# A macaron block (MoE, attention, MoE) on one core: fp16 products for the q, k and v projections, and a new order of the work around both expert stages

**Profile.** One profiled execution on the slowest core, in us unless ns is written; L12 is line 12 of the kernel. 1 busy time (PEld: TensorE's weight loads), 2 busy tenths in 40 slices (PEclk: granted clock), 3 DMA queues, 4 the chain that ended last, 5 costly groups with the idle time before them and its releaser, 6 DMA issues.

```text
span 665.6 us, 11142 instructions
## 1 busy us (share of the span) xinstructions
PE 553.4 (83%) x3716; PEld 368.1 (55%) x3716; DVE 479.8 (72%) x1013; ACT 229.7 (35%) x457; POOL 322.7 (48%) x296
## 2 busy tenths in 40 slices
PE   1586787849999999809779999989979999999970
PEld 1243333327777777505538576544457777777520
DVE  3889899767777777659887653739927777777498
ACT  1335665253333233103515252443332333332120
POOL 0364354566777776402240303035487777776360
PEclk9988997969999999958998999999989999999985
DMA  9875700144454521083300000110036355420099
GB/s 326 308 288 203 299 1 1 46 113 154 147 170 145 179 97 33 2 315 96 95 32 33 33 33 4 61 65 0 1 94 192 135 176 158 153 96 17 17 389 352
DMA packets 35554, 84.15 MB, mean 126 GB/s; under 512 B 8618, under 2 KB 8746, under 8 KB 34352
## 3 DMA queue, kind: packets, MB, share of 16 engines
q0 software_dynamic: 15040, 33.60, 15.9%
q1 hardware_dynamic: 13408, 37.13, 15.4%
q10 hardware_dynamic: 7056, 12.74, 5.0%
HBM read 61.92 MB, written 37.22 MB: 149 GB/s over the span
## 4 chain that ended last, share of the span: by engine, by line
PE 58%; DVE 26%; issue 6%; ACT 3%; DMA 3%; POOL 3%; ACTq 0%; DVEq 0%; POOLq 0%; SPq 0%
PE bank L641 13%; PE bank L875 6%; PE bank L876 6%; PE bank L879 6%; PE bank L856 6%; DVE x L966 4%; DVE w L983 4%; DVE x L964 4%; PE bank L894 3%; DVE st L992 3%; PE bank L775 2%; PE bank L817 2%; PE bank L809 2%; PE bank L782 2%; PE bank L650 2%
## 5 line engine op out<-in xcount | busy, mean ns | idle before, releaser
L382 POOL DMA_INDIRECT y_d<-xT,sidx x94 | 95.1, 1012 | 59.2 <-DVE xT L1238 54.5
L376 POOL DMA_INDIRECT work<-xn_d,gidx x94 | 97.6, 1038 | 32.1 <-issue 26.3
L875 PE MATMUL bank<-w,xT 128*128 x376 | 88.8, 276 | 0.0
L876 PE MATMUL bank<-w,xT 128*128 x376 | 88.7, 276 | 0.0
L569 ACT ACTIVATE xT<-bank 128x128 f32<-128x128 f32 x94 | 26.1, 278 | 169.8 <-PE bank L879 169.8
L351 POOL TENSOR_TENSOR rstd<-veps,mhalf 128x4 f32<-128x4 f32 x12 | 13.4, 1120 | 145.7 <-DVE veps L1001 145.7
L641 PE MATMUL bank<-xT,sw 128*128 128x512 f16 x336 | 79.0, 393 | 4.4 <-ACT shared L494 2.2
L1217 DVE TENSOR_TENSOR xT<-xT,bank 128x128 f32<-128x128 f32 x94 | 27.1, 288 | 76.1 <-ACT xT L569 76.1
L641 PE MATMUL bank<-w,work 128*128 x282 | 76.2, 379 | 0.0
L1229 DVE TENSOR_TENSOR xT<-bank,xT 128x512 f16<-128x512 f32 x94 | 63.9, 681 | 10.4 <-ACT xT L575 10.4
L1238 DVE COPY xT<-bank 128x512 f32<-128x512 f32 x94 | 64.0, 681 | 0.9 <-PE bank L641 0.9
(11 more groups left out here) (183 smaller groups left out, 1106.8 us busy)
## 6 DMA issues: line engine op xcount, KB each, us to landing
xT<-y_d SPq DMA_DIRECT2D x16, 512.0 KB, 6.6
w<-w_in SPq DMA_DIRECT2D x7, 1024.0 KB, 6.8
xn_d<-xn ACTq DMA_DIRECT2D x20, 256.0 KB, 2.0
work<-y_d SPq DMA_DIRECT2D x10, 512.0 KB, 7.1
x<-x_in SPq DMA_DIRECT2D x4, 1024.0 KB, 12.7
out<-x ACTq DMA_DIRECT2D x16, 256.0 KB, 5.4
w<-w_in SPq DMA_DIRECT2D x1, 3584.0 KB, 11.7
xn_d<-work ACTq DMA_DIRECT2D x12, 256.0 KB, 2.3
```

The lines of the kernel that those rows point to most:

```text
L376: pool.indirect_dma_start(xg[:, s, :], None, xn_d[l][:, :], bass.IndirectOffsetOnAxis(ap=gidx[:, b:b + 1], axis=0), bounds_check=last_toke ...
L382: pool.indirect_dma_start(y_d[l][:, :], bass.IndirectOffsetOnAxis(ap=sidx[:, b:b + 1], axis=0), yo[:, s, :], None, bounds_check=last_resul ...
L875: pe.matmul(o, xgT[:, r, c, 0, :], weights(c, 0), start=False, stop=False)
L876: pe.matmul(o, xgT[:, r, c, 0, :], weights(c, 1), start=False, stop=False)
```

**Old kernel.**

| | before |
|---|---|
| median of 3 runs | 670.16 us |
| profiled execution: time / span | 667.51 us / 665.6 us |
| TensorE matmul (PE) busy | 553.4 us, 83% of the span |
| VectorE (DVE) busy | 479.8 us, 72% |
| GpSimd (POOL) busy | 322.7 us, 48% |
| ScalarE (ACT) busy | 229.7 us, 35% |
| chain that ended last, by engine | PE 58%, DVE 26%, issue 6%, ACT, DMA and POOL 3% each |
| q and k matmuls (L775, fp32, 64 records) | 28.2 us busy |
| v matmuls (L782 fp32, 128 records; bias L784, 16) | 18.1 and 3.7 us busy |

**Task.**

```python
x = x + 0.5 * ffn(layernorm(x))
x = x + attn(layernorm(x))
x = x + 0.5 * ffn(layernorm(x))

# attn: one head of 128
q, k, v = split(x @ Wqkv + bqkv)             # Wqkv is 512 x 384
out = softmax(q @ k.T / sqrt(128)) @ v @ Wo + bo
# ffn: 16 experts of 512 -> 128 -> 512, each token takes two of them
scores = softmax(x @ router_w + router_b) + router_bias
idx = top2 of scores, within the best two of four groups of experts
y = sum over the two of score * expert(x)    # (silu(x@w1+b1) * (x@w2+b2)) @ w3 + b3
z = shared(x)                                # the same form, 512 -> 256 -> 512
return y + z
```

**Patch.**

- q, k and v are each the sum of three fp16 products; `Wqkv` is loaded raw into a part of `xT` and split into halves during blocks 8 to 14 of the first experts stage, and every transposed tile of the attention gets a low part on VectorE. The bias of v goes through `Wo` once, by one matmul, and is added to the output bias.
- The first attention group's statistics are aggregated for three tiles first, then for the fourth.
- The first four tiles of `x` are loaded one by one.
- In layer 1 the shared expert of groups 1 and 3 alone stands ahead of the experts; that of groups 2 and 0 stands behind them. The table of slots follows at once, and GpSimd starts the gathers itself. A tile of groups 2 and 0 waits for its own shared result only.
- The last four rows of layer 1 are transposed together behind the first gate product, and the router's exponential comes between the second and third activation of that shared part.
- Experts' results stand in `shared` instead of `xT`; six places, not eight, take the results of layer 1, and the sync engine's queue stores the output, in turn with these loads.

```diff
-        wqkv = work[:, 0:1536].rearrange("p (c n) -> p c n", c=KC)
+        wqkv = work[:, 0:1536].bitcast(F16).rearrange("p (c v n) -> p c v n", c=KC, v=2)
+        raw_wqkv = xT[:, 2, :, :].rearrange("p c n -> p (c n)")[:, 0:1536].rearrange("p (c n) -> p c n", c=KC)
+        SPLIT_AT = [8, 10, 12, 14]
...
-        ex2 = xT[:, 2, :, :].rearrange("p c n -> p (c n)")
...
-        yo = ex2[:, :].rearrange("p (s n) -> p s n", s=RING)
+        yo = shared[:, :].rearrange("p (s n) -> p s n", s=RING)
...
-        BEFORE = [G, G - 1]
+        BEFORE = [G, G - 2]
...
-        YIN_AT = [0, 1, 2, 3, 6, 7, 4, 5] + [0, 1, 6, 7] * 2 + [2, 6, 7, 8, 9, 10, 11, 12] * 2
+        LAST = [2, 6, 7, 10, 11, 12]
+        YIN_AT = [0, 1, 2, 3, 6, 7, 4, 5] + [0, 1, 6, 7] * 2 + [LAST[n % len(LAST)] for n in range(NT)]
...
+                    if l == 0:
+                        sp.wait_ge(wqlo_s, KC)
...
-            sp.dma_start(x[:, 0:GT, :], xv[:, 0:GT, :]).then_inc(x_s[0], 16)
+            for i in range(GT):
+                sp.dma_start(x[:, i, :], xv[:, i, :]).then_inc(x0_s[i], 16)
...
             sp.wait_ge(eid_s, 1)
-            sp.dma_start(wqkv, wqkv_in).then_inc(attw_s, 16)
+            sp.wait_ge(zc_s, NT)
+            sp.dma_start(raw_wqkv, wqkv_in).then_inc(wqkv_s, 16)
             sp.dma_start(wo, wo_in).then_inc(attw_s, 16)
-            for l in range(2):
-                for t in range(NT):
-                    load_results(l, t)
+            for t in range(NT):
+                load_results(0, t)
+            for m in range(len(LAST)):
+                load_results(1, m)
+            for m, t in enumerate(TILES[1]):
+                sp.wait_ge(comb_s, NT + m + 1)
+                sp.dma_start(out[t * P:(t + 1) * P, :], x[:, t, :]).then_inc(out_s, 16)
+                if m + len(LAST) < NT:
+                    load_results(1, m + len(LAST))
+            sp.wait_ge(out_s, 16 * NT)
...
-            pool.wait_ge(bo_in_s, 16)
-            rsqrt(STAT_ORDER.index(("a", 0)))
+            n = STAT_ORDER.index(("a", 0))
+            pool.wait_ge(var3_s, 1)
+            pool.tensor_tensor(rstd[:, n, 0:GT - 1], veps[:, n, 0:GT - 1], mhalf[:, 0:GT - 1], ALU.pow).then_inc(rstd3_s, 1)
+            pool.wait_ge(var_s, n + 1)
+            pool.tensor_tensor(rstd[:, n, GT - 1:], veps[:, n, GT - 1:], mhalf[:, GT - 1:], ALU.pow).then_inc(rstd_s, 1)
+            pool.wait_ge(bva_s, 1)
...
             for g in TURN[1][:BEFORE[1]]:
                 shared_part(1, g)
+            rows_ready(1)
+            for b in range(RING):
+                gather(1, b)
             experts(1)
...
-            last_rows = [[("f1", 3, 0)], [("f1", 3, 1), ("f1", 3, 2)], [("f1", 3, 3)], []]
+            last_rows = [[("f1", 3, i) for i in range(GT)], [], [], []]
...
+                        if m == 0 and u == l * G + BEFORE[l]:
+                            for s in range(RING):
+                                act.wait_ge(put_s[s], ring_base(l + 1, s))
...
+                    if l and m == 1 and u == G:
+                        router_exp(l)
                     if m == 2:
                         high_part(0)
                     if m < 2 * SF - 1:
                         spread(m)
                 high_part(1)
-                if between:
-                    between(l)
...
+                    if l == 0 and b in SPLIT_AT:
+                        act.wait_ge(wqkv_s, 16)
+                        c = SPLIT_AT.index(b)
+                        nc.scalar.activation(wqkv[:, c, 0, :], raw_wqkv[:, c, :], ACT.Copy, scale=WS).then_inc(wqhi_s, 1)
...
-                        if u == 2 * G - 1 and i == 0:
-                            pe.wait_ge(yo_s, 2 * NB)
+                        if u == l * G + BEFORE[l] and i == 0:
+                            pe.wait_ge(yo_s, (l + 1) * NB)
...
-                src = xT[:, XT_SLOT["a", g], :, :]
+                src = halves_of("a", g)
                 if n == 0:
-                    pe.wait_ge(trc_s, TR_AT["a", g, GT - 1] + 1)
+                    pe.wait_ge(trlo_s, lows(TR_AT["a", g, GT - 1]))
+                    if g == 0:
+                        pe.wait_ge(wqlo_s, KC)
                     if g:
                         pe.wait_ge(exp_s, g * GT)
                 if n < 2:
                     for c in range(KC):
-                        ins = pe.matmul(bank[3 + n][:, :], wqkv[:, c, n * HD:(n + 1) * HD], src[:, c, :], start=(c == 0), stop=(c == KC - 1))
+                        ins = product(bank[3 + n][:, :], lambda v: wqkv[:, c, v, n * HD:(n + 1) * HD], lambda v: src[:, c, v, :],
+                                      c == 0, c == KC - 1)
                     ins.then_inc(qkv_s, 1)
                     return
                 if g:
                     pe.wait_ge(qkvc_s, 3 * g)
                 for i in range(GT):
                     for c in range(KC):
-                        ins = pe.matmul(bank[5][:, i * P:(i + 1) * P], src[:, c, i * P:(i + 1) * P], wqkv[:, c, 2 * HD:3 * HD],
-                                        start=(c == 0), stop=False)
-                    ins = pe.matmul(bank[5][:, i * P:(i + 1) * P], sel_bv[:, :], b12[:, 0:HD], start=False, stop=True)
+                        ins = product(bank[5][:, i * P:(i + 1) * P], lambda v: src[:, c, v, i * P:(i + 1) * P],
+                                lambda v: wqkv[:, c, v, 2 * HD:3 * HD], c == 0, c == KC - 1)
                 ins.then_inc(qkv_s, 1)
...
             experts(0)
+            pe.wait_ge(attw_s, 16)
+            pe.matmul(bank[2][:, :], keep[:, C_BQKV + 2:C_BQKV + 3].to_broadcast([P, P]), wo, start=True, stop=True).then_inc(bv_s, 1)
             for i in range(GT):
                 fill("a", 0, i)
-            pe.wait_ge(attw_s, 32)
             for g in range(G):
                 attention(g)
             shared_part(1, 1, beside=last_rows)
-            shared_part(1, 3, between=prefix)
-            shared_part(1, 2, within=table)
+            shared_part(1, 3, within=prefix)
+            table(1)
             experts(1)
+            shared_part(1, 2)
             shared_part(1, 0)
...
-                if n == NT + GT * BEFORE[1]:
-                    ve.wait_ge(zadd_s, 2 * NT)
+                if m >= GT * BEFORE[l]:
+                    ve.wait_ge(zadd_s, n + 1)
...
-                if i == 0:
+                if (kind, g) == ("a", 0) and i < GT - 1:
+                    ve.wait_ge(rstd3_s, 1)
+                else:
...
-                    if beside[0] != "a" and i < GT - 1:
+                    if i < GT - 1:
                         low_part(*beside, i)
                     if i:
                         add(i - 1)
                         tile_stats("f1", g, i - 1)
-                if beside[0] != "a":
-                    low_part(*beside, GT - 1)
+                low_part(*beside, GT - 1)
                 add(GT - 1)
...
+                    if l == 0 and b in SPLIT_AT:
+                        c = SPLIT_AT.index(b)
+                        ve.wait_ge(wqhi_s, c + 1)
+                        ve.scalar_tensor_tensor(out=wqkv[:, c, 1, :], in0=raw_wqkv[:, c, :], scalar=WS, in1=wqkv[:, c, 0, :],
+                                                op0=ALU.mult, op1=ALU.subtract).then_inc(wqlo_s, 1)
...
             experts(0)
-            for i in range(GT):
-                combine(0, i)
-                tile_stats("a", 0, i)
-            group_stats("a", 0)
+            ve.wait_ge(bo_in_s, 16)
+            ve.wait_ge(bv_s, 1)
+            ve.tensor_tensor(bo[:, :], bank[2][:, :], bo[:, :], ALU.add).then_inc(bva_s, 1)
+            first = STAT_ORDER.index(("a", 0))
+            for tiles, ready in ((range(GT - 1), var3_s), (range(GT - 1, GT), var_s)):
+                for i in tiles:
+                    combine(0, i)
+                    tile_stats("a", 0, i)
+                ve.wait_ge(bn_s, first * GT + tiles[-1] + 1)
+                for i in tiles:
+                    ins = ve.bn_aggr(mv[:, first, i, :], st6[:, 1, i, :])
+                settle(ins)
+                ve.tensor_scalar(veps[:, first, tiles[0]:tiles[-1] + 1], mv[:, first, tiles[0]:tiles[-1] + 1, 1], EPS, None, ALU.add).then_inc(ready, 1)
             for i in range(GT):
                 normalize("a", 0, i)
+            for i in range(GT):
+                low_part("a", 0, i)
             for i in range(GT):
```

More of the change, by code:

```diff
@@ L82, in macaron_kernel @@
         sel_sb3 = sb("sel_sb3", [P, P], BF16)
-        sel_bv = sb("sel_bv", [P, P], BF16)
         eoh = sb("eoh", [P, NBP], BF16)
@@ L162, in macaron_kernel @@
         keep_in_s, once_s, rw_s, x_s = sem("keep_loaded"), sem("once_loaded"), sem("rw_loaded"), [sem(f"x_loaded{g}") for g in range(G)]
+        x0_s = [sem(f"x_tile_loaded{i}") for i in range(GT)]
         sw12_s, sw3_s, w12_s, w3_s = sem("sw12_loaded"), sem("sw3_loaded"), [sem(f"w12_loaded{n}") for n in range(8)], sem("w3_loaded")
-        attw_s, bo_in_s = sem("attn_weights_loaded"), sem("attn_bias_loaded")
```

(34 more changed lines are left out.)

**Outcome.** New time over old: 1.0106, so slower.

The changed kernel took 676.64 us (median of 4 runs, 675.42 to 677.39) against 669.4 us for the kernel before, run beside it: ratio 1.0106, 95% interval 1.0078 to 1.0133. It is slower by about 7 us. The profiled execution has a span of 673.1 us against 665.6 us.

What follows compares the result with a forecast made beforehand. Bounds: TensorE in attention groups 1 to 3, VectorE in group 0 and the end (then the shared chain), small operations in layer 1 routing. Terms -3, -5.5, +7.5, about -1: near -2 us, giving 668 us, range 659 to 675.

Steps and rivals of the forecast that it cites:

- net 5 to 6 us shorter: Routing of layer 1: gathering straight after the index saves about 10 us, the moved exponential gives back some 4 us.
- a gain of 10 us: Routing of layer 1: gathering straight after the index, not behind part of the third shared expert, saves about 10 us.
- The exponential's term: Routing of layer 1: exponential waits for the last logits, holding back down products, next gate products and counts; some 4 us lost.
- 7 to 8 us longer: End: with two shared parts there, it becomes bound by the shared chain instead of VectorE, 7 to 8 us longer.
- the forecast's end at 673 us: End: last GpSimd add about 20.5 us later, near 670 us; a combine and the store follow, to about 673.
- 2 to 4 us shorter: Attention in sum: fp16 products gain in groups 1 to 3, group 0 pays for low parts; 2 to 4 us shorter.
- the 3.5 us forecast: Attention group 0: low parts cost about 4.5 us, less 1 us from the early statistics.
- 8 less 2: Attention groups 1 to 3: fp16 projections save some 8 us, less about 2 us of waits for low parts.
- -1 for the rest: Whole kernel outside attention, routing and end: about 1 us shorter.
- The strongest way to slower: Layer 1: exponential's wait delays counts, experts start hardly earlier, the end still pays its 8 us: 675 us.

Runs made afterwards that it cites:

- run 36: Not a follow-up run: the words say that TensorE runs 36 gate matmuls, in 10.60 us in the changed kernel.

**Why the prediction was wrong.**

**The main cause.** Forecast were 668 us, within 659 to 675; measured were 676.64 us. The changed kernel is about 7 us slower than before (ratio 1.0106) because the router of layer 1 was rearranged: its exponential was moved in front of the third activation of the first shared part, and the last four rows were transposed in one bunch. With the exponential alone put back behind that part's activations the kernel took 671.94 us instead of 676.64; with the rows spread over the gate products as well, 669.82 us, against 669.44 us for the kernel before (ratio 1.0009, 0.9999 to 1.0019). These two small moves are 6.8 us of the slowdown, 4.7 and 2.1 when they are put back in this order; the rows were not put back alone. All the rest together, fp16 projections, early statistics and the shared part moved behind the experts, sums to nothing that could be measured.

**How the two moves cost.** The last row's logits are computed only behind all gate products of the shared part. ScalarE, with its fixed order, waited 5.5 us for them, ran the exponential at 448.75 us, loaded the table of the other function again for 1.28 us, and did the third activation at 450.43 us, 7.3 us later than with the exponential put back. The down products, the next shared part's gate products and the counts of tokens per expert stood behind it. The bunch of rows made TensorE wait for their low parts and then run 36 gate matmuls in 10.60 us instead of three times 2.60; the first of them ran at the lower of the clock's two levels, 1.2 GHz (granted clock 0.51 over 5.5 us, starts of weight loads 0.43 us apart; 0.21 us at 2.4 GHz). In two other traces with the rows together the same 36 took 9.1 us. The counts came 40.7 us after the last attention add instead of 33.9.

The Trainium skill, page "ScalarE: Activation LUTs", section "What ACT_TABLE_LOAD costs", gives about 1283 ns for the load and about 1380 ns more for a drain. This case agrees with the first (1.28 us in the trace) and not with the second: the exponential ended at 449.12 us and the Silu behind the reload began at 450.43 us, 1.31 us later.

**Routing, "net 5 to 6 us shorter": wrong, this is the step that failed.** The stage from the last attention add to the second block's transposes stayed at 64.0 us (63.8 before). The forecast was a gain of 10 us, less 4 us for the exponential. The exponential's term was right in mechanism and size: put back alone, it gave 4.2 us in the stage and 4.7 us in the median. The other two failed. The bunch of rows, with TensorE's wait and its lower clock behind it, was put at nothing; it cost 3.3 us in the stage and 2.1 us in the median. And gathering straight after the index without the third shared part in front was put at 10 us and gave 7.4, from 63.8 us to 56.5 with exponential and rows put back. (The 10 us had been read from a landing at 491.1 us, which was the second gather's; TensorE transposed the first block at 488.55 us.) That move by itself is worth 10.8 us: with the shared part of group 2 ahead again, and exponential and rows as before, the stage is 67.2 us. But this is 3.4 us more than in the kernel before. The likely reason, which no run shows alone, is that the counts were moved in among the second part's gate products, where TensorE waits 2.8 us for VectorE instead of 0.2; the forecast has no term for it.

**The end, 7 to 8 us longer: right in its cause, a little short.** From VectorE's last copy of an expert result to the end of the span it was 48.0 us instead of 39.2, 8.8 us more. With the shared part of group 2 put back ahead of the experts, and the store queue left as changed, the end was 39.8 us. So the second shared chain is the cause, and not the stores that now share a queue with the loads. That the forecast's end at 673 us was met (673.1) is luck: the last GpSimd add ended at 666.1 us and not near 670, and behind it VectorE had more than one combine to do, as the last four tiles' combines started at 661.6 us and ended at 670.4.

**But the move of that part is neutral.** It costs 8.2 to 9.0 us at the end and gives 9.5 to 10.8 us ahead of the experts; in the medians it is worth 0.2 us (676.48 against 676.64) with the router as changed, and 0.6 us (670.45 against 669.82) with the router as before.

**Attention, "2 to 4 us shorter": too hopeful.** TensorE's part was sized rightly: q and k 5.37 instead of 6.88 us, v 2.68 us, and over the whole stage 7.7 us less busy. But one trace shows the stage 1.2 us shorter, and over the five kernels with these projections and their low parts it is 145.4 to 147.6 us against 146.7. VectorE's 16 low parts of 0.7 us took it back: with them left out, and TensorE's work the same, the stage was 140.8 us and the kernel 662.28 us. They cost 4.0 us in the first group, where VectorE was the one waited for. With them that group became 3.2 us longer than before, close to the 3.5 us forecast (4.5 less 1). The fp16 products gained 1.4 and 2.7 us in the last two groups and nothing in the second, 4 us in all, where 8 less 2 had been counted.

**The sum and the range.** Forecast were -3 for attention, -5.5 for routing, +7.5 for the end and -1 for the rest; the profiled executions show -1.2, +0.2, +8.8 and -0.2. Routing is 5.7 us of the miss of about 9. The strongest way to slower was named in the main as it happened, the exponential's wait delaying the counts until the experts start hardly earlier, with 675 us. But slower by over 0.5% had a chance of only 0.23, and the range ended at 675, under the measured 676.64 us.

**What to carry to other kernels.**

Where each engine has one fixed order, an operation that waits for a late input must not be put ahead of ready work on the same engine: look up in the trace when its last input comes, and put it behind what is ready by then. Faster products that need an extra operation on another engine pay only in stretches where that other engine has slack; price them stretch by stretch, not by the engine's busy time. A large block moved from one side of a stage to the other can change both sides by 8 to 11 us and the kernel by less than 1, so the gain in front and the loss behind have to be sized together.

**What was not expected of the hardware.**

TensorE's clock fell in a short stretch. The timeline of the changed kernel has TensorE's weight loads (PEld) of the gate products; below it, busy time and granted clock of the stretch ahead of them and of the slow one (columns: stretch, us, PE, PEld, DVE, ACT, POOL, clock, DMA, GB/s).

```profile
436.30 0.15 PEld L665 LDWEIGHTS bank<-xT,sw 128*128 128x128 f16 x1 [0.28 <-issue]
436.72 0.15 PEld L665 LDWEIGHTS bank<-xT,sw 128*128 128x128 f16 x1 [0.28 <-issue]
...
441.77 4.42 PEld L665 LDWEIGHTS bank<-xT,sw 128*128 128x128 f16 x21 [0.20 <-issue]
```

```profile
431.00:436.30 5.30, 2.86 (x41) 2.07 (x40) 3.57 (x7) 2.28 (x4) 0.00 (x0) 0.86 0.52 195
436.30:441.80 5.50, 5.50 (x15) 1.99 (x14) 0.00 (x0) 0.57 (x1) 0.00 (x0) 0.51 0.02 6
```

In the 5.3 us ahead of them TensorE did transposes and router matmuls and was busy for 2.9 us. Then these loads, and the matmuls with them, start 0.43 us apart for 5.5 us, at the lower of the two levels (1.2 GHz); the last 21 take 0.21 us each, at 2.4 GHz. The granted clock was 0.91 from 426.7 to 482.8 us in the changed kernel and 1.00 from 427.2 to 477.7 us in the kernel before.

In the end of the changed kernel a combine of VectorE, which reads two tensors from SBUF, took 0.75 us alone and 1.52 to 1.76 us beside a TENSOR_TENSOR of GpSimd. Four additions of GpSimd in a row took 5.83 and 6.78 us there, and 4.93 us in the routing, where VectorE did its small operations. The Trainium skill, page "SBUF — State Buffer", section "Who interferes with whom", says that a VectorE instruction with two SBUF inputs contends with a GpSimd instruction that reads SBUF. This case agrees: where adds and combines run side by side, as at the end, both take longer than alone.
